# Two graph layers on one core: gathered rows shared anew between SyncE and ScalarE, and fetched earlier

## The diff under test

The same two tiles of each block are fetched by hand, but each of them is split by rows: rows 0 to 69 by SyncE, rows 70 to 127 by ScalarE. The numbers of these rows are multiplied by 64 (the bytes of a row) once, by ScalarE in the stage that sorts the edges, stored in a tensor of their own, and loaded from there; the table is addressed by bytes, so a register holds the offset itself. Numbers come into registers 32 at a time rather than 16. SyncE fetches its rows of the first six blocks before it waits for the start of the layer, and stays six blocks ahead; ScalarE fetches its rows of the first seven blocks between its two parts of the norm (in the second layer, before the first scaling), and after that all its rows of a block before it scales that block's four units. The loads of the numbers come behind the norm's own loads. On TensorE the eight step numbers of a group are loaded without bounds.

```diff
-SP_TILE = SPAN - 1
-ACT_TILE = SPAN - 2
-BY_HAND = 2
-LOADED = 16
+HAND = 2
+BY_HAND = [2] * RING
+SP_ROWS = 70
+ACT_ROWS = P - SP_ROWS
+LOADED = 32
+AHEAD = 6
+EARLY_ROWS = 7
...
-def fetch_rows(eng, nc, out, table, numbers, a, z, landed):
-    for n in range(a, z, LOADED):
-        _, nums = nc.values_load_multi_w_load_instructions(numbers[:, n:n + LOADED], engines=[eng.engine])
+def fetch_rows(eng, nc, out, table, numbers, landed):
+    count = numbers.shape[1]
+    for n in range(0, count, LOADED):
+        z = min(n + LOADED, count)
+        _, nums = nc.values_load_multi_w_load_instructions(numbers[:, n:z], engines=[eng.engine])
         for j, v in enumerate(nums):
-            eng.dma_start(out[n + j:n + j + 1, :], table[bass.ds(v, 1), :]).then_inc(landed, 16)
+            eng.dma_start(out[n + j:n + j + 1, :].bitcast(U8),
+                          table[bass.ds(v, FEAT * 4)].rearrange("(a f) -> a f", a=1)).then_inc(landed, 16)
...
+            act.wait_ge(wide_read, 2 * batches)
+            last = typ8[:, :].rearrange("p (b t) -> p b t", t=SPAN)[:, :, SPAN - HAND:]
+            nc.scalar.activation(hand[:, :, :], last, ACT.Copy, scale=float(FEAT * 4)).then_inc(hand_ready, 1)
...
             for b in range(RING):
                 sp.dma_start(idx[:, b, :], env.idx1_d[:, b * SPAN:(b + 1) * SPAN]).then_inc(idx_in[b], 16)
-                load_nums(0, b)
             if norm:
                 norm.sp(sp)
+            for b in range(RING):
+                load_nums(slice(b, b + 1), b)
             sp.dma_start(bias_in[:, :], bias.rearrange("(a c) -> a c", a=1).to_broadcast([P, FEAT])
                          ).then_inc(root_in, 16)
+            for b in range(AHEAD):
+                gather(0, b)
             sp.wait_ge(started, 1)
...
             with sp.Fori(0, TURNS - 1) as i:
                 for b in range(RING):
-                    gather(i, b)
+                    gather(i + (b + AHEAD) // RING, (b + AHEAD) % RING)
                     sp.wait_ge(scaled, (i * RING + b + 1) * UNITS)
...
+            if norm:
+                norm.act_flags(act)
+            for b in range(EARLY_ROWS):
+                gather(0, b)
+            if norm:
+                norm.act_list(act)
+                act.wait_ge(norm.list_read, norm.batches)
+            for b in range(EARLY_ROWS):
+                for u in range(UNITS):
+                    scale(0, b, u, UNIT)
             with act.Fori(0, TURNS - 1) as i:
                 for b in range(RING):
+                    turn, slot = i + (b + EARLY_ROWS) // RING, (b + EARLY_ROWS) % RING
+                    gather(turn, slot)
                     for u in range(UNITS):
-                        gather(i, b, u)
-                        scale(i, b, u, UNIT)
+                        scale(turn, slot, u, UNIT)
...
                     _, where = nc.values_load_multi_w_load_instructions(
-                        env.steps[0:1, bass.ds(m * SPAN + g * GROUP, GROUP)], engines=[pe.engine],
-                        min_val=0, max_val=RTILES * GROUP - 1)
+                        env.steps[0:1, bass.ds(m * SPAN + g * GROUP, GROUP)], engines=[pe.engine])
```

More of the change, by code:

```diff
@@ L7 @@
 U16 = mybir.dt.uint16
+U8 = mybir.dt.uint8
 I16 = mybir.dt.int16
@@ L69 @@
 LAST_UNIT = FULL_TILES + 1 - (TILES - UNIT)
-SP_TILE = SPAN - 1
-ACT_TILE = SPAN - 2
-BY_HAND = 2
-LOADED = 16
+HAND = 2
[5 more added lines that the diff above has]
+EARLY_ROWS = 7
+BLOCKS = TILES // SPAN
 UNITS0 = SPAN0 // UNIT
@@ L78 @@
 assert STEPS - (WINS - 1) <= TILES and ACC_WINS >= WINS - 1 + GROUP and WINS0 == SETS * TPW
+assert 0 < AHEAD < RING and 0 < EARLY_ROWS < RING and BLOCKS == TURNS * RING and max(BY_HAND) <= HAND
 assert ROUNDS * PER_ROUND <= GATES and HOLD + 1 < RING and RING0 >= 3
@@ L188, in stage_edges @@
         got = s.sb("got", [P, 2, SPAN // PARTS, P], I32)
+        hand = x_sb[:, :, :].rearrange("p a b -> p (a b)")[:, 0:BLOCKS * HAND].bitcast(I32).rearrange(
+            "p (b t) -> p b t", t=HAND)
         pad = s.sb("pad", [16, (TILES * P - EDGES) // 16], I32)
@@ L202, in stage_edges @@
             "got_turned"), s.sem("got_used")
-        idx0_ready, idx1_ready, wide_turned, wide_read, idx_out = map(s.sem, (
-            "idx0_ready", "idx1_ready", "wide_turned", "wide_read", "idx_out"))
+        idx0_ready, idx1_ready, wide_turned, wide_read, hand_ready, idx_out = map(s.sem, (
+            "idx0_ready", "idx1_ready", "wide_turned", "wide_read", "hand_ready", "idx_out"))
         stored = [s.sem(f"stored{b}") for b in range(2)]
@@ L252, in _ @@
             sp.dma_start(env.idx1_d, typ8[:, :]).then_inc(idx_out, 16)
-            sp.wait_ge(idx_out, 32)
+            sp.wait_ge(hand_ready, 1)
+            sp.dma_start(env.hand_d, hand[:, :, :].rearrange("p b t -> p (b t)")).then_inc(idx_out, 16)
+            sp.wait_ge(idx_out, 48)
             sp.wait_ge(tables_back, 96)
@@ L899, in pe, with act_flags @@
             last.then_inc(self.list_turned, 1)
-    def act(self, act):
+    def act_flags(self, act):
         for n, starts in enumerate(self.keep_sets):
@@ L907, in act, with act_list @@
             self.nc.scalar.copy(self.keep_turned[:, 0:width], self.keep_turn_ps[:, 0:width]).then_inc(self.keep_read, 1)
+    def act_list(self, act):
         view = self.env.big0[:, :].rearrange("q (p k) -> q k p", k=PER)
@@ L1030, in stage_layer @@
         by_node = lambda d: d.rearrange("(w n) f -> n w f", n=P)
+        hand_d = env.hand_d.rearrange("e (b t) -> b t e", t=HAND)
+        table_bytes = table.rearrange("n f -> (n f)").bitcast(U8)
         block = s.block()
@@ L1034, in _, with load_nums @@
         def _(sp):
[L1035 to L1038, removed]
+            def load_nums(at, b):
+                n = BY_HAND[b]
+                for to, a, z in ((env.sp_nums, 0, SP_ROWS), (env.act_nums, SP_ROWS, P)):
+                    sp.dma_start(to[:, b, 0:n, :].rearrange("a t e -> a (t e)"), hand_d[at, HAND - n:, a:z]
+                                 ).then_inc(nums_in[b], 16)
             def gather(i, b):
@@ L1044, in gather @@
                 sp.sem_inc(sp_claimed, 1)
-                fetch_rows(sp, nc, rows[:, b * SPAN + SP_TILE, :], table, env.sp_nums[:, b, :], 0, P, sp_rows[b])
+                for t in range(BY_HAND[b]):
+                    fetch_rows(sp, nc, rows[0:SP_ROWS, (b + 1) * SPAN - BY_HAND[b] + t, :], table_bytes,
+                               env.sp_nums[:, b, t, :], sp_rows[b])
             for b in range(RING):
                 sp.dma_start(idx[:, b, :], env.idx1_d[:, b * SPAN:(b + 1) * SPAN]).then_inc(idx_in[b], 16)
-                load_nums(0, b)
             if norm:
                 norm.sp(sp)
+            for b in range(RING):
+                load_nums(slice(b, b + 1), b)
             sp.dma_start(bias_in[:, :], bias.rearrange("(a c) -> a c", a=1).to_broadcast([P, FEAT])
                          ).then_inc(root_in, 16)
+            for b in range(AHEAD):
+                gather(0, b)
             sp.wait_ge(started, 1)
@@ L1064, in _ @@
                                  ).then_inc(idx_in[b], 16)
-                    load_nums((i + 1) * RTILES, b)
-            for b in range(RING - 1):
+                    load_nums(bass.ds((i + 1) * RING + b, 1), b)
+            for b in range(AHEAD, RING - 1):
                 gather(TURNS - 1, b)
@@ L1085, in _, with gather @@
                 for b in range(RING):
-                    gather(i, b, UNIT - BY_HAND)
+                    gather(i, b, UNIT - BY_HAND[b])
             for b in range(RING):
-                gather(TURNS - 1, b, UNIT - BY_HAND if b < RING - 1 else LAST_UNIT)
+                gather(TURNS - 1, b, UNIT - BY_HAND[b] if b < RING - 1 else LAST_UNIT)
         @block.scalar
         def _(act):
[L1092 to L1103, removed]
+            def gather(i, b):
+                act.wait_ge(nums_in[b], (i + 1) * 32)
+                act.sem_inc(act_claimed, 1)
+                act.wait_ge(free, i * RING + b + 1)
+                act.sem_inc(act_claimed, 1)
+                for t in range(BY_HAND[b]):
+                    fetch_rows(act, nc, rows[SP_ROWS:P, (b + 1) * SPAN - BY_HAND[b] + t, :], table_bytes,
+                               env.act_nums[:, b, t, :], act_rows[b])
             def scale(i, b, u, count):
-                by_hand = BY_HAND if u == UNITS - 1 and count == UNIT else 0
+                by_hand = BY_HAND[b] if u == UNITS - 1 and count == UNIT else 0
                 if u < UNITS - 1:
@@ L1109, in scale @@
                 else:
-                    act.wait_ge(landed[b][u], i * (16 * (UNIT - BY_HAND)) + 16 * (count - by_hand))
+                    act.wait_ge(landed[b][u], i * (16 * (UNIT - BY_HAND[b])) + 16 * (count - by_hand))
                 if by_hand:
-                    act.wait_ge(sp_rows[b], (i + 1) * (16 * P))
-                    act.wait_ge(act_rows[b], (i + 1) * (16 * P))
+                    act.wait_ge(sp_rows[b], (i + 1) * (16 * SP_ROWS * by_hand))
```

(19 more changed lines are left out.)

## What the kernel has to compute

```python
# x (50000, 16), src and dst (850000,), dst sorted, one type per edge
x = _layernorm(x + _L0_gnn_ref(x, W, Bv, src, dst, edge_type_6))     # 5 types, nodes of 8 rows
def rgcn_conv(x, src, dst, edge_type, W, root, bias):                # 8 relations, 50000 nodes
    x_src = x[src]
    for r in range(NUM_RELATIONS):
        msg = msg + jnp.where((edge_type == r)[:, None], x_src @ W[r], 0)
    cnt = zeros((num_nodes, NUM_RELATIONS)).at[dst, edge_type].add(1.0)
    norm = 1.0 / jnp.maximum(cnt[dst, edge_type], 1.0)
    agg = jax.ops.segment_sum(msg * norm[:, None], dst, num_segments=num_nodes)
    return agg + x @ root + bias
h = jax.nn.relu(rgcn_conv(x, src, dst, type8, W1, root1, b1))
h = rgcn_conv(h, src, dst, type8, W2, root2, b2)
x = _layernorm(x + jax.nn.log_softmax(h, axis=1))
```

## The kernel as it stood

| what | us |
|---|---|
| median of 3 runs | 18338.87 (18289.29 to 18340.29) |
| profiled execution, its own time | 18246.83 |
| its span in the trace | 18245.0 |
| GpSimd busy | 13098.1 (72%) |
| TensorE matmul busy | 7678.6 (42%) |
| VectorE busy | 3705.8 (20%) |
| ScalarE busy | 2971.1 (16%) |

### Profiler output for the unedited kernel

The page is one execution under the profiler, slowest core; times in us unless marked ns, Lnnn a source line. Parts: engine busy times, 40 slices in busy tenths (PEclk is TensorE's granted clock), DMA queues, the critical chain, the costliest instruction groups (busy, mean ns, idle before and its releaser), DMA issues. The chain is left out here.

```text
span 18245.0 us, 363864 instructions
## 1 busy us (share of the span) xinstructions
PE 7678.6 (42%) x33299; PEld 6915.0 (38%) x33300; DVE 3705.8 (20%) x4254; ACT 2971.1 (16%) x13733; POOL 13098.1 (72%) x13775
## 2 busy tenths in 40 slices
PE   4443044444444444444445344444444444444443
PEld 2331044444444443343343343434334333343332
DVE  4225711111111111111112111111111111111113
ACT  2001011111111111111111111111111111111111
POOL 4773775777777777777774777777777777777774
PEclk7556555555555555555556555555555555555555
DMA  3213100000000000000002200000000000000001
GB/s 111 53 52 96 13 8 7 8 8 8 8 8 8 8 8 8 8 8 8 8 8 53 24 8 8 8 8 8 8 8 8 8 8 8 8 8 8 8 8 12
DMA packets 811843, 307.11 MB, mean 17 GB/s; under 512 B 509877, under 2 KB 779563, under 8 KB 809153
## 3 DMA queue, kind: packets, MB, share of 16 engines
q0 software_dynamic: 441536, 164.46, 8.2%
q1 hardware_dynamic: 315453, 126.54, 3.0%
q10 hardware_dynamic: 53142, 1.88, 0.2%
HBM read 207.94 MB, written 87.17 MB: 16 GB/s over the span
## 5 line engine op out<-in xcount | busy, mean ns | idle before, releaser
L121 POOL DMA_INDIRECT l_rows<-table,l_idx x12870 | 12228.5, 950 | 4502.7 <-issue 3925.9
L1150 PE MATMUL l_ps<-l_rows,l_hot 128*128 x28160 | 6319.5, 375 | 136.1
L1150 PEld LDWEIGHTS l_ps<-l_rows,l_hot 128*128 128x128 f32 x28160 | 6139.3, 331 | 462.2 <-issue 462.2
L1116 ACT ACTIVATE l_rows<-l_rows,all_big 128x16 f32<-128x16 f32 x13282 | 2728.2, 293 | 13022.6 <-DMA l_rows<-table,l_idx 7045.1
L1147 PE MATMUL l_ps<-l_zero 1*128 1x128 bf16 x1760 | 457.9, 260 | 8902.1 <-issue 8888.0
L1147 PEld LDWEIGHTS l_ps<-l_zero 1*128 1x128 bf16 x1760 | 174.4, 99 | 9040.0 <-issue 9040.0
L1178 DVE TENSOR_TENSOR all_big<-all_big,l_ps 128x128 f32 x1760 | 506.4, 288 | 13222.6 <-PE l_ps L1150 13222.6
L1184 DVE TENSOR_TENSOR l_hot<-l_ps,all_local 128x1024 f32<-128x1024 f32 x1760 | 2124.9, 1218 | 50.4 <-issue 50.0
L121 POOL DMA_INDIRECT s_rows<-table,s_idx x832 | 785.0, 943 | 318.9 <-issue 253.2
L591 PEld LDWEIGHTS s_ps<-s_rows,s_hot 128*128 128x128 f32 x1792 | 382.7, 324 | 85.8 <-issue 85.6
L591 PE MATMUL s_ps<-s_rows,s_hot 128*128 x1792 | 413.7, 424 | 0.0
(11 more groups left out here) (184 smaller groups left out, 1497.0 us busy)
## 6 DMA issues: line engine op xcount, KB each, us to landing
l_rows<-table ACTq DMA_DIRECT2D x26368, 0.1 KB
l_rows<-table SPq DMA_DIRECT2D x26368, 0.1 KB
l_rows<-table,l_idx POOLq DMA_INDIRECT x12870, 2.4
table<-midt_out SPq DMA_DIRECT2D x49, 512.0 KB, 3.3
table<-x1t_out SPq DMA_DIRECT2D x48, 512.0 KB
table<-ed_out SPq DMA_DIRECT2D x48, 320.0 KB
s_rows<-table,s_idx POOLq DMA_INDIRECT x832, 2.5
idx_d<-ed_typ SPq DMA_DIRECT2D x2, 3328.0 KB
```

Source lines behind the costliest of these rows:

```text
L121: pool.indirect_dma_start(out=out[:, j, :], out_offset=None, in_=table, in_offset=bass.IndirectOffsetOnAxis(ap=idx[:, j:j + 1], axis=0)).t ...
L1116: last = nc.scalar.activation(at, at, ACT.Copy, scale=env.big0[:, bass.ds((i * RING + b) * SPAN + j, 1)])
L1150: last = nc.tensor.matmul(sums[g % 2][:, bass.ds((v % GROUP) * FEAT, FEAT)], hot[:, g % 2, j, :], rows[:, bass.ds(v // GROUP, 1), :].rearr ...
```

## Forecast, written ahead of the run

GpSimd's gathers were taken to set the pace, about 77 us a block. From 18339 us, 125 for its wait and 10 for the layers' ends came off, 3 for copying and storing numbers was added: about 18207 us, range 18150 to 18275.

## Measured

The edit saved 0.71% of the run time.

| what | before | after |
|---|---|---|
| median us | 18337.28 (18289.29 to 18340.29, 6 runs) | 18183.64 (18181.35 to 18237.11, 6 runs) |
| ratio, with its 95% interval | | 0.9929 [0.9915, 0.9943] |
| profiled execution, its own time | 18246.83 | 18207.2 |
| GpSimd's longest wait for TensorE | 124.5 | 0.3 |
| start of the last gather to the first use of the sums, first layer | 35.95 | 47.70 |

The kernel became faster. Of the 153.6 us between the medians about 102 are the change's: every kernel here has times at two levels about 55 us apart (its first stage takes either of two durations), the medians mix them, and level against level the change is worth 103 us (18284.7 to 18182.0, medians of 10 and 4 runs) and 101 us (18337.6, median of 11 runs, to 18237.1, one run; the traced run lies between). The 10 and 11 runs are those of the kernel before that were taken with the experiments.

A forecast was written before the change was run, and what follows sets the result against it.

The forecast's parts named there:

- GpSimd's floor stays: In both layers GpSimd's gathers set the pace; it keeps 62 tiles a block, about 77 us a block.
- In the steady state the cheaper rows win nothing: Moving 12 rows to SyncE makes ScalarE's block about 68 us and SyncE's 64, both under GpSimd's 77, so nothing is won.
- The early rows fit into ScalarE's idle 468 us: Before the norm's copies: ScalarE's seven blocks of 58 rows twice, at 0.43 us a row, take about 350 us.
- All of the 124.5 us goes: First layer: nearly all of GpSimd's wait for TensorE goes; nine spans at 58 us instead of 69 gain about 100 us.
- TensorE's steps without checks are faster: On TensorE, steps without checks gain more on top of the nine spans' about 100 us; no separate size given.
- The ends of the layers get 5 us shorter each: At the end of each layer, faster TensorE steps save an estimated 5 us.
- The strongest way to be slower: Second layer, no norm: early rows well over 350 us stall GpSimd about 150 us, giving 18365 us; chance of slower 0.05.

## Looking back

### Why the prediction was right, and which of its terms were not

The main cause is shown: rows fetched by hand before the norm is ready take ScalarE's issue out of the first blocks (seven of nine), so TensorE frees the gather ring by the time GpSimd has filled it. GpSimd's longest wait for TensorE fell from 124.5 us to 0.3 us. With only this part done in the kernel before, the wait was 15.2 us and the median fell from 18333.31 to 18183.84 us (ratio 0.9933; 113 and 116 us at the two levels, some 55 us apart, at which the times of every kernel here lie); with this part all but undone in the kernel after (one block fetched ahead), 62.6 us of wait came back and the kernel took about 60 us more at either level. The rest of the change also shortens the wait, but is not needed: with fetching ahead alone the kernel was 11 to 15 us faster than with the whole change, chiefly because the rest makes the ends of the two layers 12 us longer each.

- **GpSimd's floor stays: right.** Its issue time between gathers was 3925.9 us before and 3925.7 us after, with the same 12870 gathers of 950 ns mean. The Trainium skill, "Perfetto Trace Analysis", section "DMA Instruction — SWDGE (GPSIMD)", says that the profiled end of such an instruction is when the last descriptor has been written, not when the data has moved; this agrees with the trace, where a gather is done on GpSimd after 0.94 us and lands 2.4 us (median) after its issue.
- **In the steady state the cheaper rows win nothing: right.** ScalarE needs 54.38 us for its rows and 13 us for scaling, SyncE 64 us, both under GpSimd's 77 us a block. That ScalarE would issue a row at the old price of 0.43 us was wrong: it took 0.469 us.
- **The early rows fit into ScalarE's idle 468 us: right, at a higher price.** They took 392 us, not 350, and ended 74 us before the norm's copies.
- **All of the 124.5 us goes: right, by a wrong sum.** I had TensorE at 7.23 us a group and 58 us a span, read from two groups of one unit. Every second group, which by the code also loads a number to wait on, takes 8.1 us, so a span is 61.4 us. Nine spans alone would then have left some wait: 15.2 us with fetching ahead alone. The rest came from a part that the prediction did not price, the loads of the row numbers moved behind the norm's loads: the norm's own loads then came right behind 13 transfers rather than 39, VectorE began the norm 15.9 us after GpSimd's first gather rather than 34.0, and TensorE's first product came 536.7 us after that gather, against 557.4 with fetching ahead alone and 567.4 before. This is read from the traces; no run moves these loads alone. The ring came free with nothing to spare, so that the whole wait went is in part luck.
- **TensorE's steps without checks are faster: wrong.** Groups came every 8.1 and 7.3 us by turns with the bounds on the step numbers put back and without them.
- **The ends of the layers get 5 us shorter each: wrong, and of the other sign.** They grew from 36 to 48 us. ScalarE fetches a whole block's rows for 54 us and then releases three units at once; TensorE has stood idle (18.1 us in one steady block) and is then behind when GpSimd ends, with six groups still to start rather than four. With the fetch in quarters before each unit again, the second layer's end was 35.5 us and the gain over before some 25 us larger (on another chip, level against level). This gave back a fifth of what the change won.
- **The strongest way to be slower**, the second layer's early rows without a norm to hide them, held in its first half: the early rows took 393 us, and ScalarE's first scaling there came 402 us after GpSimd's first gather. No wait followed, because GpSimd needs about 1006 us to fill the ring (13 blocks of 62 gathers at 1.2487 us), and TensorE's ninth span ended about 962 us after that first gather.

The sum by the traces: 124.5 us of wait less, 14.9 us more between the layers, 12.2 us more at the end, 2.1 us more before the first layer: 95 us. At the two levels of the times it is 101 and 103 us. I forecast 132 us. Against the sum by the traces that is 37 us too much, and the layers' ends are all of it: I had them 10 us shorter in sum, and the stretches behind the two layers took 27 us more. The median showed 154 us, since four of six runs were at the lower level, against one of six runs of before: that the forecast lies within 24 us of the measured median owes something to luck.

### What to carry to other kernels

Find the one wait on the binding engine and ask which engine idles earlier while its inputs are already there: work moved into that idle time is worth at most that wait. When small DMAs are issued by an engine that also releases work downstream, keep their issue in pieces between the releases, because a block in one piece turns an even flow into bursts and the consumer ends late. To compare two traces, first lay the stages that were not touched beside each other; what differs there is not the change's.

### What the hardware showed that was not expected

- The same matmuls of the first stage ran at 521 ns in two of seven traces and at 785 ns in five, the kernel before being among both. In the stretch from 100 to 125 us the granted clock reads 1.00 (2.4 GHz) in both, and TensorE is busy for all of it, with 87 matmuls in the one and 50 in the other. What chooses is open; no run here tells. Windows of two traces of the kernel before, the first and the later (stretch and its length in us, then busy us and instructions of PE, PEld, DVE, ACT and POOL, then granted clock, DMA share, GB/s):

```profile
100.00:125.00 25.00, 25.00 (x87) 10.21 (x85) 24.93 (x3) 11.64 (x39) 0.00 (x0) 1.00 0.41 158
```

```profile
100.00:125.00 25.00, 25.00 (x50) 9.12 (x49) 24.93 (x3) 6.46 (x21) 0.00 (x0) 1.00 0.24 92
```

- GpSimd's gathers had a median of 944 ns in five traces and 947 ns in two. Over the second layer that is 8033.8 us against 8051.3 us in two executions of the same kernel, first gather to last. Of the five traced executions with the long first stage, the two at 947 ns lie at the upper level of their kernel's times (18336.78 and 18241.6 us), and the three at 944 ns lie 26 to 35 us below it, the traced run of the kernel after among them.
- TensorE's busy time rose from 7678.6 to 9751.6 us with the same matmuls at the same pace, and fell back to 7741.5 us with the bounds put back. Page of after, then of the kernel with bounds:

```profile
PE 9751.6 (54%) x33299; PEld 7846.5 (43%) x33300; DVE 3706.6 (20%) x4254; ACT 2923.7 (16%) x13734; POOL 13099.2 (72%) x13775
```

```profile
PE 7741.5 (42%) x33299; PEld 6933.6 (38%) x33300; DVE 3706.7 (20%) x4254; ACT 2923.8 (16%) x13734; POOL 13132.4 (72%) x13775
```

The Trainium skill, "Perfetto Trace Analysis", section "Identifying the Most-Contended Engine", says that matmul busy time is no good measure of how close TensorE is to its limit, and takes the matmuls' share of peak FLOP/s and the weight loads' busy share instead. The first half agrees with these pages; the weight loads' share moved too, from 38% to 43%, with nothing gained or lost, so here the pitch from group to group was the measure.
